# Products without a reader between two units of attention, and a later place for one store of V

### Which function is being tuned?

```python
# x: (4, 2048, 512) float32; 16 heads of 32; FFN is 64 small networks of 16 hidden units
x = x + 0.5 * ffn(layernorm(x))
b, t, d = x.shape                                  # the attention, on layernorm(x)
qkv = layernorm(x) @ Wqkv.T + bqkv
qkv = qkv.reshape(b, t, H, 3 * DH).transpose(0, 2, 1, 3)
q, k, v = jnp.split(qkv, 3, axis=-1)
q = q * rope + _rotate(q) * (1.0 - rope)
k = k * rope + _rotate(k) * (1.0 - rope)
att = jnp.einsum('bhtd,bhsd->bhts', q, k) * (1.0 / math.sqrt(DH))
att = softmax(jnp.where(causal, att, -jnp.inf))
y = jnp.einsum('bhts,bhsd->bhtd', att, v)
x = x + y.transpose(0, 2, 1, 3).reshape(b, t, d) @ Wproj.T + bproj
x = x + 0.5 * ffn(layernorm(x))
```

### What was edited?

Two things. First, `spare_products` goes through the steps with the model's clock. From the time when the first key tile's scores of a unit have been ordered and all earlier units taken until that unit's first "pv", it looks at every chunk, st and pv before which the model has TensorE waiting for 0.18 us or more, and puts one to three products of 128 by 512 ahead of it. They multiply a block of K with the unit's Q into `Y_BANK`; the unit's first "pv", which starts the bank anew, overwrites them. The first of them in each unit but the first waits until the unit before has been taken out of the bank. Second, the store of the last group's V is issued after everything else of stage one, that is behind `load_second_queries` and the last stores of K, and not at the step of its last projection.

```diff
@@ sync_part of stage one
                 elif (kind, *x) == ("norm", 1):
                     reload_x(g)
-                elif (kind, *x) == Q_USES[-1] and g != KG - 2:
+                elif (kind, *x) == Q_USES[-1] and g < KG - 2:
                     store_v(g)
                 elif (kind, *x) == ("rope", GT - 1):
                     reload_rope(g)
+            store_v(KG - 1)
@@ attention
     bank_of, user_before = score_banks(steps)
+    spares = spare_products(steps)
+    first_spare = {}
+    for x, (unit, _) in spares.items():
+        first_spare.setdefault(unit, x)
@@
+    def spare(pe, step):
+
+        (hg, g), many = spares[step]
+        a = hg % 2
+        if step == first_spare[hg, g] and unit_at[hg, g] > 0:
+
+            of = UNITS[unit_at[hg, g] - 1]
+            pe.wait_ge(y_taken, nth["take", *of])
+        for _ in range(many):
+            pe.matmul(ps[:, Y_BANK, :], k_sb[a][:, 0, 0:P], q_sb[a][:, 0, GTOK * g:GTOK * g + GTOK], start=True, stop=True)
+
     def tensor_step(pe, kind, *x):
+        if (kind, *x) in spares:
+            spare(pe, (kind, *x))
         if kind == "chunk":
             chunk(pe, *x)
@@
+SPARE_FROM, SPARE_TIME, MOST_SPARES = 0.18, 0.22, 3
@@
+def spare_products(steps):
+
+
+    clock, spares, taken, begun = Clock(), {}, 0, None
+    for x in steps:
+        if x[0] == "st" and x[3:] == (0, HG - 1):
+            begun = x[1:3]
+        if x[0] == "take":
+            taken = UNITS.index(x[1:3]) + 1
+        if begun and UNITS.index(begun) == taken and x[0] in ("chunk", "st", "pv"):
+            wait = clock.ready(x) - clock.now["pe"]
+            if wait >= SPARE_FROM:
+                spares[x] = begun, min(MOST_SPARES, max(1, int(wait / SPARE_TIME)))
+        if x[0] == "pv" and x[1:4] == (*(begun or (None, None)), 0):
+            begun = None
+        clock.take(x)
+    return spares
```

### What did one profiled run look like?

How to read it: one execution, slowest core, us unless ns; L and a number is a source line. 1 busy time by engine, 2 the same in 40 slices (tenths; PEclk the granted TensorE clock), 3 DMA queues, 4 the chain that set the end, 5 groups by cost and what they waited for, 6 DMA issues and landing times.

```text
span 601.9 us, 9151 instructions; the slowest of 8 cores (595.2 to 601.9 us)
## 1 busy us (share of the span) xinstructions
PE 556.0 (92%) x3340; PEld 352.1 (59%) x3340; DVE 420.1 (70%) x1022; ACT 280.8 (47%) x609; POOL 254.1 (42%) x143
## 2 busy tenths in 40 slices
PE   0787999999899998999999989999999999999897
PEld 0524786777788875655456544565445654458774
DVE  4775878839548688768677694677866776647842
ACT  2436215331311012546655576565665568741464
POOL 1090341072081585606562666737547389120000
PEclk9967999999999997798999989999899999999999
DMA  8912032514696566899600960008700043000002
GB/s 188 309 46 106 0 124 88 192 36 139 193 168 181 106 194 176 146 207 181 184 1 1 237 166 19 1 1 198 171 1 0 2 124 140 1 2 1 1 36 105
DMA packets 49692, 62.75 MB, mean 104 GB/s; under 512 B 4304, under 2 KB 31952, under 8 KB 49584
## 3 DMA queue, kind: packets, MB, share of 16 engines
q1 hardware_dynamic: 49568, 61.79, 39.3%
q10 hardware_dynamic: 80, 0.39, 0.5%
HBM read 39.63 MB, written 22.64 MB: 103 GB/s over the span
## 4 chain that ended last, share of the span: by engine, by line
PE 77%; ACT 7%; DVE 6%; DMA 5%; issue 2%; SPq 1%; ACTq 0%; DVEq 0%
PE ps L464 14%; PE ps L1113 12%; PE ps L1139 12%; PE ps L1156 12%; PE ps L1176 6%; PE ps L1772 4%; ACT s_probs L1214 3%; PE ps L452 3%; DMA s_q<-q_t 2%; PE ps L411 2%; PE ps L444 2%; ACT f_hid L535 1%; PE ps L1741 1%; PE ps L423 1%; DMA k_t<-f_qk_parts 1%
## 5 line engine op out<-in xcount | busy, mean ns | idle before, releaser
L1214 ACT ACTIVATE s_probs<-ps 128x512 f32<-128x512 f32 (+3 forms) x384 | 162.4, 503 | 67.3 <-PE ps L1139 63.1
L1241 DVE TENSOR_REDUCE s_chunk_max<-ps 128x1 f32<-128x512 f32 x192 | 126.8, 684 | 53.2 <-PE ps L1113 52.9
L1079 POOL TENSOR_TENSOR s_sums<-s_probs 128x2048 f32<-128x2048 f32 (+1 forms) x26 | 111.4, 4285 | 71.1 <-ACT s_probs L1214 36.6
L1113 PE MATMUL ps<-s_k,s_q 96*128 96x512 f32 (+1 forms) x320 | 123.0, 436 | 7.0 <-DMA s_q<-q_t 3.0
L1139 PE MATMUL ps<-s_q,s_k 106*128 106x512 f32 (+3 forms) x384 | 120.5, 381 | 4.1 <-ACT s_probs L1214 2.9
L464 PE MATMUL ps<-f_w_mm,f_xt 128*128 128x512 f32 x480 | 117.1, 396 | 0.6 <-DVE f_xt L617 0.6
L378 POOL TENSOR_TENSOR f_products<-f_projected,f_rope 128x512 f32<-128x512 f32 x48 | 61.8, 1322 | 112.9 <-DVE f_projected L652 99.4
L464 PEld LDWEIGHTS ps<-f_w_mm,f_xt 128*128 128x128 f32 x480 | 89.0, 188 | 21.3 <-DVE f_xt L617 1.9
L1139 PEld LDWEIGHTS ps<-s_q,s_k 106*128 106x128 f32 x384 | 70.8, 194 | 37.3 <-ACT s_probs L1214 21.3
L1113 PEld LDWEIGHTS ps<-s_k,s_q 96*128 96x128 f32 x320 | 61.0, 198 | 48.4 <-ACT s_probs L1214 15.2
L1238 DVE CUSTOM_DVE_ANT_0 ps<-ps,s_masks_bf 128x256 f32<-128x256 f32 (+1 forms) x128 | 70.7, 563 | 15.5 <-PE ps L1113 15.1
(11 more groups left out here) (102 smaller groups left out, 655.3 us busy)
## 6 DMA issues: line engine op xcount, KB each, us to landing
s_k<-k_t SPq DMA_DIRECT2D x21, 512.0 KB, 11.9
k_t<-f_qk_parts SPq DMA_DIRECT2D x32, 256.0 KB, 3.7
s_q<-q_t SPq DMA_DIRECT2D x21, 256.0 KB, 15.7
q_t<-f_qk_parts SPq DMA_DIRECT2D x16, 256.0 KB, 2.9
v_all<-f_projected SPq DMA_DIRECT2D x4, 1024.0 KB, 7.4
s_v<-v_all SPq DMA_DIRECT2D x8, 512.0 KB, 17.5
f_x_sb<-in_x SPq DMA_DIRECT2D x3, 1024.0 KB, 6.8
f_projected<-in_w_qkv SPq DMA_DIRECT2D x4, 768.0 KB, 13.2
```

The costliest lines, as they stand in the source:

```text
L1079: eng.tensor_tensor(out, source, probs[:, tile_at[x] % PROB_SLOTS, :, c0:], ALU.add)\
L1113: mm = pe.matmul(bank[:, 0:width], q_sb[a][0:3 * DH, h, row:row + P], k_sb[a][0:3 * DH, h, GTOK * c:GTOK * c + width], start=True, stop=True)
L1214: act.activation(probs[:, tile % PROB_SLOTS, h, c0:GTOK], ps[:, bank_of["st", hg, g, t, h], c0:GTOK], ACT.Exp)\
L1241: dve.tensor_reduce(largest, scores, AX_X, ALU.max).then_inc(max_free, 1)
```

### How long did it take before?

| | |
|---|---|
| time, median of 3 runs | 603.87 us (602.49 to 605.59) |
| profiled execution: its own time | 603.62 us |
| its span on the slowest core (core 4) | 601.9 us |
| spans of the eight cores | 595.2 to 601.9 us |
| mean granted TensorE clock of the cores | 0.960 (core 4) to 0.974 |
| busy: TensorE, VectorE, ScalarE, GpSimd | 556.0, 420.1, 280.8, 254.1 us |
| chain that ended last: TensorE, ScalarE, VectorE, DMA | 77%, 7%, 6%, 5% of the span |
| 120 to 240 us / 250 us on | end of stage one with the first score chunks / attention and stage three |

### Faster or slower?

New time over old: 0.9932, so faster.

| | before | with the change |
|---|---|---|
| time, median of 11 runs | 604.86 us | 600.28 us |
| ratio | | 0.9932, 95% interval 0.9913 to 0.9952 |
| profiled execution: own time, span of the slowest core | 603.62, 601.9 us | 600.95, 599.2 us (core 7) |
| spans of the eight cores | 595.2 to 601.9 us | 594.1 to 599.2 us |
| mean granted clock of the cores | 0.960 to 0.974 | 0.971 to 0.988 |

What follows compares the result with a forecast made beforehand. TensorE was taken to bound the kernel, busy for 92% of the span. Store wait 1.8 us, clock 1 us and products 2 us net sum to 4.8 us, taken as 4 us: 600.0 us, range 595.5 to 604.5.

Steps and rivals of the forecast that it cites:

- The store, 1.8 us for the wait and 1 us for the clock: End of stage one: store behind query loads removes TensorE's 1.77 us wait (1.8 us); clock rises sooner, about 1 us more.
- The products give back 3 to 4 us: Between units: spare products in TensorE's holes recover a third to a half of the clock loss, 3 to 4 us.
- the four dips counted: Unit boundaries: one loses 2.8 us, two later ones about 2 us each, a fourth near 512 us is alike.
- The sum of 8 to 9 us that was put as lost: Total put as lost to the lowered TensorE clock at four unit boundaries, 8 to 9 us.
- The products cost 1.5 to 2 us: Spares standing in the way of real products, at half clock, or waiting for the bank copy cost 1.5 to 2 us.
- The sum, 4.8 us, and 4 us taken: Whole kernel: 1.8 + 1 + 2 = 4.8 us gained, taken as 4 us as the slowest core isn't always profiled.
- The way to the other side, the first unit's products pushing the chain at half clock: First unit: a dozen spares of about 0.45 us push the chain, clock drops still come: 607 us; slower given 0.13.

### Why was the prediction right?

The main cause of the 4.1 us: products that nobody reads, put into the holes between the units, keep TensorE's clock from falling to 0.50 behind the third and the fifth unit's end, and the same went for the seventh. A stretch here is the time from the copy that ends one unit to the copy that ends the next. With the products the stretches behind these three ends took 54.7, 53.2 and 34.3 us, without them 56.2, 54.6 and 35.9 us (medians over the cores), 4.5 us less together; the other four stretches lost 2.2 us. With the same places and waits but no product in them the third and fifth stretch took 56.3 and 54.6 us, at a granted clock of 0.50 on all eight cores; in four kernels with the products it fell in neither on any core. The seventh is less sure: the clock fell in it on six cores before, on three with the waits alone and on none with the products, and two cores of the kernel before already took 33.9 and 34.0 us. The moved store adds a smaller part at the end of stage one.

The Trainium skill says the same of the clock in TensorE: Matmul & The Clock Gate, under "What's actually happening": the default state of the clock is throttled, and activity releases the throttle. The traces agree: a window of 2 us behind a boundary was at 0.50 before and at 1.00 with the products. With products a quarter as wide the trace also shows that cores can differ: behind the third end all eight had the same hole of 1.07 to 1.11 us, and the clock fell on five and stayed on three.

The kinds of gain were foreseen rightly; that the time came out within 0.3 us of the 600.0 us forecast is in part luck: the store was put too high and what the products give back too low, and the two together gave more than the sum of each alone (4.1 against 2.5 us). Step by step:

- *The store, 1.8 us for the wait and 1 us for the clock.* The wait was there and went: the loads of queries land in 4.2 us in place of 7.8 us, and with the store moved alone no core waited for them. This alone gave a ratio of 0.9982 (0.9967 to 0.9998), 1.1 us. One step that was too large is that the wait of one core was taken for all. Before the change the stretch from the first scores by key tile to the first product with the probabilities took 11.0 to 11.1 us on four cores and 12.7 to 13.5 us on the four that waited (1.77 to 2.53 us); the store's move left the first about as they were and took the longest to 11.7 us. It was worth an estimated 1.4 to 1.8 us on the cores that were behind, by these ranges, and little on the rest. The other is the clock: it did rise sooner, but not by the store alone. TensorE's time at half clock there was 10.2 to 13.7 us before, with the store alone and with the products alone, and 6.8 us only with the store moved and the first unit's six products beside it.
- *The products give back 3 to 4 us.* They gave 4.5 us by the medians (1.55, 1.39 and 1.58 us). But one of the four dips counted, that near 270 us (0.72 over 10 us), was no boundary dip: it begins ahead of the first unit's end, before that boundary's added products, which start behind the copy at 275.9 us and so can't touch it. It was still there on the slowest core afterwards, with 0.77. The sum of 8 to 9 us that was put as lost held a part out of reach, and of what was in reach nearly all came back, not a third to a half.
- *The products cost 1.5 to 2 us.* They cost 2.2 us in the four stretches in which the clock hadn't fallen before (0.7, 0.5, 0.5, 0.5 us). That it is the products, not the wait for the copy, was shown by waits without products, which cost nothing there, and by products a quarter as wide, which cost 0.8 us in all.
- *The sum, 4.8 us, and 4 us taken.* Measured 4.1 us by the ratio. On the slowest cores of the two profiled executions, from the last projection to the end, it is 372.1 and 367.2 us: 4.8 us, of which the core after lost 2.1 us by a stage one that ended later. As a mean over the eight cores the same part took 369.7 and 367.3 us, only 2.4 us less: the change helps the slowest core more than the others, and the slowest core before was one of the four that waited for queries and had every dip. Store and products alone gave 1.1 and 1.4 us, 2.5 us together, by ratios of 0.9982 and 0.9977. Part of the difference can be read: in the first unit the added products made the stretch 0.9 us longer while the queries still came late (12.8 against 11.9 us), and 0.5 us shorter with the store out of the way (10.6 against 11.0 us). The rest lies within the intervals.
- *The way to the other side, the first unit's products pushing the chain at half clock.* It is real, and small: that 0.9 us, and it shows only where the store stays. There were six products, not the dozen that was assumed.

What stays open: with the whole change the clock fell once more inside the first unit on six of eight cores and cost up to 1.95 us on each; without the first unit's products it fell on none. The same dip came on three cores before the change, and on three with the waits and no product at all, so whether the six products call it isn't settled; in the four kernels that have the moved store and no products in the first unit it came on 6 of 32 cores. The added products also push back what follows them, by the 0.5 us that they cost in a stretch, and no kernel here brought that delay without them (the waits alone made the longest hole 1.5 us in place of 1.4 us); that it is TensorE's work and not the delay that keeps the clock is argued from the idle times. With products in three units only, those behind whose predecessor the clock fell, the kernel should be 2.2 us better by its stretches. Its ratio, 0.9926 (0.9897 to 0.9954), isn't told apart from 0.9932, but the mean span of its cores is 592.6 us against 595.8 us with the whole change, so it is the better kernel for the mean core, as far as six executions of it show.

### What carries over to other kernels?

In this kernel products without a reader paid where TensorE's clock fell behind a hole and the work that followed was TensorE's own (1.4 to 1.6 us at each of two ends); where the clock didn't fall, they only cost (0.5 us for five products). So read the granted clock window by window, on every core, and fill only the holes that a dip follows. The hole and the dip are in different rows: on the slowest core before, the clock was still 1.00 in the 1.38 us hole that ended at 354.2 us, and fell at 357.5 us. A large store that nobody waits for goes behind the small loads that someone does, where one queue issues both (7.8 us to land behind it, 4.2 us ahead of it), and a wait is to be read on all cores before it is put into a sum, since not every core may have it (four of eight here).

### What did the hardware show that was not expected?

- Half-filled holes can be worse than empty ones for a core: with products of 128 columns the third stretch took 58.2 us on three cores, at half clock for 10.2 us, and 57.0 to 57.3 us on two, against 55.5 to 57.1 us (half clock for 3.4 to 6.8 us) in the three kernels with none at all, and 54.4 us on the three cores on which the clock stayed.
- Whether the clock falls behind the same hole differs between cores that run the same steps (five of eight behind the hole of 1.07 to 1.11 us), while the stretches are equal to within 0.1 us where it does the same: 53.15 to 53.22 us for the fifth with the products, on all cores and in four different kernels.
